# Zero padding taken out of three matmul operands of a convolution and state-space kernel

## The chip, the core and the metric

The kernel is one program on one core of a Trainium2 chip. The metric is the time of one execution on the device in microseconds (us), as the median of several runs. The core has five engines that run side by side and meet at semaphores: TensorE (PE: matmuls; PEld: the loads of its weights), VectorE (DVE), ScalarE (ACT), GpSimd (POOL) and SyncE (SP), which issues most DMA transfers.

## What is computed

Layer 0 takes an image batch of 2 x 256 x 48 x 48. The channels are split into 4 branches, so there are 8 units (2 images x 4 branches) of 64 channels and 2304 pixels. Each unit goes through this, four scan directions at once:

```python
x = x @ in_W                                             # 64 -> 128 channels
x = conv_general_dilated(x, conv_W, (1, 1), 'SAME', feature_group_count=Di, ...)   # depthwise 3x3
x = silu(x + conv_b)
xs = stack([x0, x1, x0[..., ::-1], x1[..., ::-1]], 1)    # x1 is x0 with rows and columns swapped
dbl = einsum('bkdl,kcd->bkcl', xs, x_proj_W)             # 4 + 16 + 16 rows a direction
dts, Bmat, Cmat = split(dbl, [R, R + N], axis=2)
delta = softplus(einsum('bkrl,kdr->bkdl', dts, dt_W) + dt_b)
# then a scan over 2304 steps: h = h * exp(delta * A) + (delta * u) * B; y = sum(h * C)
```

Then come the merge of the directions with a norm and a projection. Layer 1 is attention over 4608 tokens and a mixture of 8 experts, of which each token takes two. The change lies in layer 0, in what comes ahead of the scan.

## The kernel before, in words

The phases run one after the other, each in a block of its own that all engines enter together: `setup_phase`, `norm_phase`, `delta_phase`, `scan_phase`, `merge_phase`, and then layer 1. Only `setup_phase` and `delta_phase` are touched.

`setup_phase` makes the weights. `w_pair` (128 rows) holds two taps of the 3x3 convolution folded into `in_W`, one in rows 0 to 63 and one in rows 64 to 127; `w_one` holds the third tap in rows 0 to 63, and VectorE fills its rows 64 to 127 with zeros (L165). `w_dt` (128 rows, of which rows from 104 on are zero) and `w_dt_lo` (rows 64 to 127 zeroed at L166) are the high and the low part of `dt_W`.

`delta_phase` works unit by unit. The image lies twice in `img`: rows 0 to 63 and, one image row further, rows 64 to 127. The work of TensorE is of three kinds:

- `convolve(unit, t, first, last)` (L414): six matmuls a block of 384 pixels, `w_pair` and `w_one` in turn, all six into the one PSUM tile `ps_c`. VectorE copies `ps_c` out (`take_conv`, L513) before the next block may begin. A float32 matmul stands in the trace as two MATMUL rows with a LDWEIGHTS each.
- `project(g, b)` (L430): one matmul a block, with `w_bc`, into the one PSUM tile `ps_b`. ScalarE and VectorE take it out (`take_block`, L472, L473, L519, L521).
- `expand(g, i)` (L440, L441): for each piece of 512 pixels one matmul with `w_dt` and one with `w_dt_lo` into `ps_a` (three tiles). ScalarE then makes the absolute value (L477) and the exponential (L497) and VectorE three operations (L544, L548, L552).

A unit has two groups `g` (pixels in row order, then in column order), so there are 16 groups of nine pieces `i`. The order is written out by hand: nine convolution blocks and six projections first, and then in each group for each `i` the expansion of piece `i`, the projection of a block of the next group (six of the nine `i`), and half a convolution block of the next unit (three matmuls at `i % 3` of 0 and of 1). The convolution is done by the 13th group, so three groups have none. At the end of a group ScalarE runs three logarithms (L482), and after each first group of a unit a Silu (L463); GpSimd adds and multiplies (L567, L574), and SP stores the result (L369). At its start VectorE clears the images (L524), rows 64 to 127 of `cut` (L526), sets rows 32 to 63 to one (L527), and with a last small memset (L529) releases SP to load the first images (L347).

Of the kernel before, what the change touches and what calls it, by code (L numbers as in the profile page):

```python
# [6 lines left out]
F32 = mybir.dt.float32  # L7
BF16 = mybir.dt.bfloat16
F32R = mybir.dt.float32r
# [11 lines left out]
DM = C // BR  # L21
# [5 lines left out]
HW_ = WC // 2  # L27
STEPS = K * NCH
PAIRS = 2
STACK = 128  # L30
PIECE = 512
SOFT = (4, 12)
WARM = (1, 3, 6, 8, 10, 13, 15)
# [40 lines left out]
def setup_phase(nc, P, w, keep):  # L74

    with ExitStack() as ctx:
# [84 lines left out]
        @block.vector  # L161
        def _(dve):
            dve.wait_ge(exp_done, 1)
            dve.wait_ge(pool_set, 4)
            dve.memset(keep["w_one"][64:128, :, :], 0.0)  # L165
            dve.memset(keep["w_dt_lo"][64:128, :, :].bitcast(F32), 0.0)  # L166
            dve.wait_ge(pool_set, 5)
            dve.tensor_scalar(keep["a_neg"][:, :, :], a_exp[:, :, :], -1.0, None, ALU.mult).then_inc(a_done, 1)

            for dx in range(3):  # L170
                for half in range(2):
                    p = slice(64 * half, 64 * half + 64)
                    dve.tensor_tensor(keep["w_pair"][p, dx, :], in_w2[p, :], conv_taps[p, :, 3 * half + dx], ALU.mult)
                dve.tensor_tensor(keep["w_one"][0:64, dx, :], in_w2[0:64, :], conv_taps[0:64, :, 6 + dx], ALU.mult)
            dve.tensor_reduce(keep["d_sum"][:, :], ds4[:, :], AX.X, ALU.add)
            dve.wait_ge(bc_ps, 1)
            for p in range(PAIRS):
                for k in range(2):
                    d = p + 2 * k
                    for to, at, n in ((N * k, R, N), (2 * N + R * k, 0, R), (4 * N + N * k, R + N, N)):  # L180
                        dve.tensor_copy(keep["w_bc"][:, p, to:to + n], ps_w[:, d, at:at + n])
            dve.wait_ge(dt_cut, 1)
            dve.tensor_tensor(keep["w_dt_lo"][0:64, :, :], dt_raw[0:64, :, :], keep["w_dt"][0:64, :, :].bitcast(F32), ALU.subtract)


def norm_phase(nc, tag, src, dst, keep):
# [96 lines left out]
def delta_phase(nc, P, keep):  # L283
# [4 lines left out]
    with ExitStack() as ctx:  # L288
# [106 lines left out]
        def _(pe):  # L395
            def convolve(unit, t, first, last):
                o = ps_c[:, 0:TT]
                ov = o.rearrange("p (r w) -> p r w", w=W)
                iv = img[unit % 2][:, :].rearrange("p (r w) -> p r w", w=W)
                r0 = t * (TT // W)  # L400
                RB = TT // W
                if first == 0:
                    if t == 0:
                        pe.wait_ge(img_here[unit % 2], 32 * (unit // 2) + 32)
                    pe.wait_ge(c_taken, unit * TPI + t)
                taps = [(dx, one) for dx in (1, 0, 2) for one in range(2)]
                for n in range(first, last):
                    dx, one = taps[n]
                    a, b = max(0, 1 - dx), min(W, W + 1 - dx)
                    if one:  # L410
                        lhs, rows = keep["w_one"][:, dx, :], slice(r0 + 2, r0 + 2 + RB)
                    else:
                        lhs, rows = keep["w_pair"][:, dx, :], slice(r0, r0 + RB)
                    mm = pe.matmul(ov[:, :, a:b], lhs, iv[:, rows, a + dx - 1:b + dx - 1], start=n == 0, stop=n == 5)  # L414
                if last == 6:
                    mm.then_inc(c_full, 1)

            def project(g, b):
# [8 lines left out]
                    pe.wait_ge(lo_done, m)  # L427
                    pe.wait_ge(even_taken, (m + 1) // 2)
                x = xs[u % 3] if p == 0 else xt[u % 2]
                pe.matmul(ps_b[:, 0:TT], keep["w_bc"][:, p, :], x[:, b * TT:b * TT + TT], start=True, stop=True).then_inc(b_full, 1)  # L430

            def expand(g, i):
                n = g * IG + i
# [4 lines left out]
                for r, at, a, b in spans(i):  # L438
                    d = g % PAIRS + 2 * r
                    pe.matmul(ps_a[n % 3][:, a:b], keep["w_dt"][:, d, :], cut[g % 2][:, at:at + b - a], start=True, stop=False)  # L440
                    mm = pe.matmul(ps_a[n % 3][:, a:b], keep["w_dt_lo"][:, d, :], cut[g % 2][:, at:at + b - a], start=False, stop=True)  # L441
                mm.then_inc(a_full, 1)

            for t in range(TPI):
# [61 lines left out]
        def _(dve):  # L506
# [8 lines left out]
            def take_block(g, b):  # L515
# [2 lines left out]
                if m % 2:  # L518
                    dve.tensor_copy(bc[g % 2][:, b * TT:b * TT + TT], ps_b[0:6 * N, 0:TT]).then_inc(odd_taken, 1)  # L519
                at = slice(b * TT, b * TT + TT)  # L520
                dve.tensor_tensor(cut[g % 2][64:104, at], ps_b[0:40, 0:TT], cut[g % 2][0:40, at].bitcast(F32), ALU.subtract).then_inc(lo_done, 1)  # L521

            for k in range(2):
                dve.memset(img[k][:, :], 0.0)  # L524
            for k in range(2):
                dve.memset(cut[k][64:STACK, :].bitcast(F32), 0.0)  # L526
                dve.memset(cut[k][32:64, :].bitcast(F32), 1.0).then_inc(ones_set, 1)  # L527
            dve.wait_ge(ones_set, 2)
            last = dve.memset(mag[0][:, 0:1], 0.0)  # L529
            last.then_inc(cleared, 1)  # L530
            for t in range(TPI):
# [1330 lines left out]
def conv_attn_hybrid_kernel(nc, x, w0, w1, out):  # L1862
# [15 lines left out]
    with ExitStack() as ctx:  # L1878
# [4 lines left out]
        }  # L1883
        scan_shapes = {
            "ones_d": [128, 128], "a_neg": [D, K, N],
            "w_bc": [128, PAIRS, 128], "w_pair": [128, 3, D], "w_one": [128, 3, D],
            "conv_b": [D, 1], "onorm_g": [D, 1], "onorm_b": [D, 1], "out_W": [D, DM], "d_sum": [D, 1],
            "skip": [DM, 1],
        }
# [1 line left out]
        with nc.cleanup_on_exit(), ExitStack() as mamba:  # L1891
# [1 line left out]
            keep |= {name: m.sb(name, shape) for name, shape in scan_shapes.items()}  # L1893
            keep["b_sel"] = m.sb("b_sel", [128, N, 128], F32R)
            keep["w_dt"] = m.sb("w_dt", [STACK, K, D], F32R)
            keep["w_dt_lo"] = m.sb("w_dt_lo", [STACK, K, D], F32R)
            setup_phase(nc, P, w0, keep)
            norm_phase(nc, "norm0", x.rearrange("b c y x -> b c (y x)"), P["xn"], keep)
            delta_phase(nc, P, keep)
# [39 lines left out]
```

## Time and profile before

| what | value |
|---|---|
| median of 3 runs | 6380.88 us (6374.7 to 6394.31) |
| the profiled execution | 6374.7 us |
| its span, first to last instruction | 6372.7 us |
| TensorE clock granted, mean over the span | 0.919 of full speed |
| busy, share of the span | PE 82%, DVE 69%, POOL 66%, ACT 59% |

In the lists of time each row is: start in us, duration in us, engine, line, operation, output <- inputs, shape; and in brackets how long the engine sat idle before it and what released it. Of a matmul the shape is given as weights (rows*columns) and output. Ends of matmuls are modelled, so the distance from one start to the next tells more than a duration. "issue" means that nothing the profile shows was waited for.

### The profile page before, as it was taken

What the parts mean: (1) busy time and instruction counts of PE and PEld (TensorE: products, weight loads), DVE (VectorE), ACT (ScalarE), POOL (GpSimd) and SP (SyncE); (2) the same over time, 40 slices, a digit from 0 to 9 for tenths busy, and PEclk for the clock granted to TensorE, in tenths of its full rate; (3) what the DMA queues carried; (4) which work ended last, traced back from release to release, by engine and by line L of the source; (5) the groups of instructions that cost most, each with busy time, mean ns of one, the idle gap of its engine ahead of it and who ended that gap; (6) DMA issues with size and microseconds to landing.
All of it is one profiled execution on the core that took longest, in us unless ns stands there. A gap on an engine that the chain in (4) does not pass through costs nothing. (4 is left out here: it accounts for less than half of the span.)

```text
span 6372.7 us, 85894 instructions
## 1 busy us (share of the span) xinstructions
PE 5243.1 (82%) x22476; PEld 3559.1 (56%) x22476; DVE 4366.0 (69%) x4451; ACT 3768.5 (59%) x8015; POOL 4197.2 (66%) x2811
## 2 busy tenths in 40 slices
PE   4767489999898998998989999845699999956994
PEld 2333255555555555555555555422389999935773
DVE  2566599999999999999999999865231111154332
ACT  2555578788777887877878788635532222232332
POOL 0455689999998999999999999831034444402441
PEclk8888599999999999999999999967799999975996
DMA  3454477777777777777777777664200000012213
GB/s 90 139 188 177 186 238 249 249 241 249 240 248 243 238 248 236 249 249 239 248 236 249 249 243 249 221 220 159 72 3 0 0 0 0 0 52 90 84 58 109
DMA packets 399677, 1073.47 MB, mean 168 GB/s; under 512 B 51470, under 2 KB 94511, under 8 KB 393600
## 3 DMA queue, kind: packets, MB, share of 16 engines
q1 hardware_dynamic: 387808, 1043.07, 49.6%
q0 software_dynamic: 7584, 20.72, 1.0%
q10 hardware_dynamic: 3840, 4.72, 0.3%
q8 instruction: 160, 2.62, 0.2%
q14 instruction: 285, 2.33, 0.1%
HBM read 883.39 MB, written 184.94 MB: 168 GB/s over the span
## 5 line engine op out<-in xcount | busy, mean ns | idle before, releaser
L912 POOL TENSOR_TENSOR scan_hc<-scan_h,scan_c_rep 128x768 f32<-128x768 f32 x1536 | 2743.3, 1826 | 259.7 <-PE scan_ps_y L743 233.5
L743 PE MATMUL scan_ps_y<-scan_hc,keep_ident 128*128 128x512 f32 (+1 forms) x6144 | 2220.8, 489 | 24.4 <-ACT scan_y L778 21.0
L877 DVE TENSOR_TENSOR_SCAN scan_h<-scan_da,scan_h,scan_ps_p 128x768 f32<-128x768 f32 x896 | 1572.8, 1793 | 0.0
L743 PEld LDWEIGHTS scan_ps_y<-scan_hc,keep_ident 128*128 128x128 f32 x6144 | 1067.9, 190 | 827.7 <-issue 744.1
L834 ACT ACTIVATE scan_da<-scan_dd,layer_a_neg 128x768 f32<-128x768 f32 x1344 | 1208.8, 925 | 186.5 <-DVE scan_h L877 180.3
L795 ACT ACTIVATE scan_warm<-scan_du_t 128x128 f32<-128x128 f32 x4032 | 1243.1, 388 | 2.7 <-PE scan_ps_p L734 2.3
L1254 POOL TENSOR_TENSOR attn_e_lo<-attn_e,attn_e_hi 128x384 fp32r<-128x384 f32 x432 | 437.1, 1012 | 769.0 <-DVE attn_e_hi L1245 769.0
L877 DVE TENSOR_TENSOR_SCAN scan_h<-scan_da,scan_ps_p 128x768 f32<-128x768 f32 x448 | 760.7, 1733 | 2.0 <-ACT scan_da L834 2.0
L856 DVE TENSOR_TENSOR scan_ps_p<-scan_ps_p,scan_dd 128x768 f32<-128x768 f32 x672 | 634.1, 944 | 138.6 <-PE scan_ps_p L726 137.6
L1245 DVE CAST attn_e_hi<-attn_e 128x384 fp32r<-128x384 f32 x432 | 165.3, 383 | 713.4 <-ACT attn_e L1233 713.4
L734 PE MATMUL scan_ps_p<-keep_ident,scan_warm 128*128 128x128 f32 x4032 | 580.2, 281 | 68.4 <-DVE scan_h L877 64.6
L1233 ACT ACTIVATE attn_e<-attn_ps_s 128x384 f32<-128x384 f32 x432 | 212.6, 492 | 692.7 <-PE attn_ps_s L71 692.7
L734 PEld LDWEIGHTS scan_ps_p<-keep_ident,scan_warm 128*128 128x128 f32 x4032 | 444.5, 142 | 212.3 <-issue 136.0
L726 PE MATMUL scan_ps_p<-scan_cut,layer_b_sel 128*128 128x512 f32 x1344 | 433.5, 404 | 155.3 <-DVE scan_h L877 153.2
L726 PEld LDWEIGHTS scan_ps_p<-scan_cut,layer_b_sel 128*128 128x128 f32 x1344 | 218.6, 190 | 338.0 <-DVE scan_h L877 309.6
L906 POOL TENSOR_TENSOR scan_bu<-scan_dd,scan_b_rep 128x768 f32<-128x768 f32 x192 | 350.1, 1824 | 0.0
L567 POOL TENSOR_TENSOR delta_de<-delta_de,delta_du 128x768 f32<-128x768 f32 x96 | 173.2, 1811 | 261.0 <-ACT delta_du L482 261.0
L69 PE MATMUL attn_ps_s<-f_hi,f_lo 128*128 x864 | 293.1, 339 | 2.1 <-DVE attn_t_lo L1241 2.1
L69 PE MATMUL attn_ps_o<-attn_e_hi,attn_t_lo 128*128 128x384 f32 x864 | 291.5, 337 | 3.7 <-POOL attn_e_lo L1254 3.6
L71 PE MATMUL attn_ps_s<-f_hi 128*128 x864 | 293.0, 339 | 0.0
L70 PE MATMUL attn_ps_s<-f_lo,f_hi 128*128 x864 | 291.6, 338 | 0.0
L71 PE MATMUL attn_ps_o<-attn_e_hi,attn_t_hi 128*128 128x384 f32 x864 | 291.6, 337 | 0.0
(285 smaller groups left out, 7375.6 us busy)
## 6 DMA issues: line engine op xcount, KB each, us to landing
scan_c_rep<-bc_dram SPq DMA_DIRECT2D x1536, 384.0 KB, 4.2
scan_dd<-dd_dram SPq DMA_DIRECT2D x96, 768.0 KB, 5.6
scan_b_rep<-bc_dram SPq DMA_DIRECT2D x192, 384.0 KB, 4.9
dd_dram<-delta_de SPq DMA_DIRECT2D x96, 384.0 KB, 6.7
dd_dram<-delta_du SPq DMA_DIRECT2D x96, 384.0 KB, 7.3
y_dram<-scan_y SPq DMA_DIRECT2D x96, 384.0 KB, 4.7
merge_y<-y_dram SPq DMA_DIRECT2D x32, 1152.0 KB, 10.6
delta_img<-xn_dram SPq DMA_DIRECT2D x16, 576.0 KB, 9.7
```

The source lines that it names most:

```text
L69: pe.matmul(out, wl, xh, start=start, stop=False)
L71: return pe.matmul(out, wh, xh, start=False, stop=stop)
L726: mm = pe.matmul(ps_p[place(t) % PR][:, lo:hi], keep["b_sel"][:, n, :], cut[st % 2][:, lo:hi], start=True, stop=True)
L734: mm = pe.transpose(ps_p[place(t) % PR][:, b * 128:b * 128 + 128], warm[w % WR][:, b, :], keep["ident"][:, :])
L743: mm = pe.matmul(ps_y[:, lo:hi], keep["ident"][:, :], hc[t % HR][:, lo:hi], start=n == 0, stop=n == N - 1)
L795: last = act.activation(warm[w % WR][:, b, :], du_t[st % 2][:, b * 128:b * 128 + 128], ACT.Identity, scale=du_t[st % 2][:, at:at + 1])
L834: act.activation(dst, dd[st % 2][:, 0, :], ACT.Exp, scale=keep["a_neg"][:, k, n:n + 1]).then_inc(ex_done, 1)
L856: dve.tensor_tensor(x, x, dd[st % 2][:, 1, :], ALU.mult).then_inc(mult_done, 1)
L877: dve.tensor_tensor_scan(view(h[n]), view(x), view(y), start, ALU.mult, ALU.add).then_inc(scan_done, 1)
L906: pool.tensor_tensor(bu[f % SR][:, :], dd[st % 2][:, 1, :], b_rep[f % SR][:, :], ALU.mult).then_inc(bu_done, 1)
L912: pool.tensor_tensor(hc[t % HR][:, :], h[t % N][:, :], c_rep[t % CR][:, :], ALU.mult).then_inc(hc_done, 1)
L1254: pool.tensor_tensor(e_lo[j % 4][:, :], e[j % 4][:, :], e_hi[j % 4][:, :].bitcast(F32), ALU.subtract).then_inc(lo_done, 1)
```

## The change

`STACK` goes from 128 to 104. `w_one` and `w_dt_lo` shrink to 64 rows, `w_dt` and `cut` to 104; `w_bc` from 128 to 96 columns. The matmuls with `w_one` and `w_dt_lo` read the first 64 rows of the image and of `cut` alone, and the projection writes 96 rows of PSUM. The zero fills of the rows that are gone go too (two small ones in `setup_phase`, two of 64x2304 in `delta_phase`), and with them a wait of VectorE on its own semaphore.

```diff
--- before.py
+++ after.py
@@ -27,7 +27,7 @@
 HW_ = WC // 2
 STEPS = K * NCH
 PAIRS = 2
-STACK = 128
+STACK = 104
 PIECE = 512
 SOFT = (4, 12)
 WARM = (1, 3, 6, 8, 10, 13, 15)
@@ -162,8 +162,6 @@
         def _(dve):
             dve.wait_ge(exp_done, 1)
             dve.wait_ge(pool_set, 4)
-            dve.memset(keep["w_one"][64:128, :, :], 0.0)
-            dve.memset(keep["w_dt_lo"][64:128, :, :].bitcast(F32), 0.0)
             dve.wait_ge(pool_set, 5)
             dve.tensor_scalar(keep["a_neg"][:, :, :], a_exp[:, :, :], -1.0, None, ALU.mult).then_inc(a_done, 1)
 
@@ -171,7 +169,7 @@
                 for half in range(2):
                     p = slice(64 * half, 64 * half + 64)
                     dve.tensor_tensor(keep["w_pair"][p, dx, :], in_w2[p, :], conv_taps[p, :, 3 * half + dx], ALU.mult)
-                dve.tensor_tensor(keep["w_one"][0:64, dx, :], in_w2[0:64, :], conv_taps[0:64, :, 6 + dx], ALU.mult)
+                dve.tensor_tensor(keep["w_one"][:, dx, :], in_w2[0:64, :], conv_taps[0:64, :, 6 + dx], ALU.mult)
             dve.tensor_reduce(keep["d_sum"][:, :], ds4[:, :], AX.X, ALU.add)
             dve.wait_ge(bc_ps, 1)
             for p in range(PAIRS):
@@ -180,7 +178,7 @@
                     for to, at, n in ((N * k, R, N), (2 * N + R * k, 0, R), (4 * N + N * k, R + N, N)):
                         dve.tensor_copy(keep["w_bc"][:, p, to:to + n], ps_w[:, d, at:at + n])
             dve.wait_ge(dt_cut, 1)
-            dve.tensor_tensor(keep["w_dt_lo"][0:64, :, :], dt_raw[0:64, :, :], keep["w_dt"][0:64, :, :].bitcast(F32), ALU.subtract)
+            dve.tensor_tensor(keep["w_dt_lo"][:, :, :], dt_raw[0:64, :, :], keep["w_dt"][0:64, :, :].bitcast(F32), ALU.subtract)
 
 
 def norm_phase(nc, tag, src, dst, keep):
@@ -408,10 +406,10 @@
                     dx, one = taps[n]
                     a, b = max(0, 1 - dx), min(W, W + 1 - dx)
                     if one:
-                        lhs, rows = keep["w_one"][:, dx, :], slice(r0 + 2, r0 + 2 + RB)
+                        lhs, rows, x = keep["w_one"][:, dx, :], slice(r0 + 2, r0 + 2 + RB), iv[0:64]
                     else:
-                        lhs, rows = keep["w_pair"][:, dx, :], slice(r0, r0 + RB)
-                    mm = pe.matmul(ov[:, :, a:b], lhs, iv[:, rows, a + dx - 1:b + dx - 1], start=n == 0, stop=n == 5)
+                        lhs, rows, x = keep["w_pair"][:, dx, :], slice(r0, r0 + RB), iv
+                    mm = pe.matmul(ov[:, :, a:b], lhs, x[:, rows, a + dx - 1:b + dx - 1], start=n == 0, stop=n == 5)
                 if last == 6:
                     mm.then_inc(c_full, 1)
 
@@ -427,7 +425,7 @@
                     pe.wait_ge(lo_done, m)
                     pe.wait_ge(even_taken, (m + 1) // 2)
                 x = xs[u % 3] if p == 0 else xt[u % 2]
-                pe.matmul(ps_b[:, 0:TT], keep["w_bc"][:, p, :], x[:, b * TT:b * TT + TT], start=True, stop=True).then_inc(b_full, 1)
+                pe.matmul(ps_b[0:6 * N, 0:TT], keep["w_bc"][:, p, :], x[:, b * TT:b * TT + TT], start=True, stop=True).then_inc(b_full, 1)
 
             def expand(g, i):
                 n = g * IG + i
@@ -438,7 +436,7 @@
                 for r, at, a, b in spans(i):
                     d = g % PAIRS + 2 * r
                     pe.matmul(ps_a[n % 3][:, a:b], keep["w_dt"][:, d, :], cut[g % 2][:, at:at + b - a], start=True, stop=False)
-                    mm = pe.matmul(ps_a[n % 3][:, a:b], keep["w_dt_lo"][:, d, :], cut[g % 2][:, at:at + b - a], start=False, stop=True)
+                    mm = pe.matmul(ps_a[n % 3][:, a:b], keep["w_dt_lo"][:, d, :], cut[g % 2][0:64, at:at + b - a], start=False, stop=True)
                 mm.then_inc(a_full, 1)
 
             for t in range(TPI):
@@ -518,14 +516,13 @@
                 if m % 2:
                     dve.tensor_copy(bc[g % 2][:, b * TT:b * TT + TT], ps_b[0:6 * N, 0:TT]).then_inc(odd_taken, 1)
                 at = slice(b * TT, b * TT + TT)
-                dve.tensor_tensor(cut[g % 2][64:104, at], ps_b[0:40, 0:TT], cut[g % 2][0:40, at].bitcast(F32), ALU.subtract).then_inc(lo_done, 1)
+                dve.tensor_tensor(cut[g % 2][64:STACK, at], ps_b[0:40, 0:TT], cut[g % 2][0:40, at].bitcast(F32), ALU.subtract).then_inc(lo_done, 1)
 
             for k in range(2):
                 dve.memset(img[k][:, :], 0.0)
             for k in range(2):
-                dve.memset(cut[k][64:STACK, :].bitcast(F32), 0.0)
-                dve.memset(cut[k][32:64, :].bitcast(F32), 1.0).then_inc(ones_set, 1)
-            dve.wait_ge(ones_set, 2)
+                last = dve.memset(cut[k][32:64, :].bitcast(F32), 1.0)
+                last.then_inc(ones_set, 1)
             last = dve.memset(mag[0][:, 0:1], 0.0)
             last.then_inc(cleared, 1)
             for t in range(TPI):
@@ -1883,7 +1880,7 @@
         }
         scan_shapes = {
             "ones_d": [128, 128], "a_neg": [D, K, N],
-            "w_bc": [128, PAIRS, 128], "w_pair": [128, 3, D], "w_one": [128, 3, D],
+            "w_bc": [128, PAIRS, 6 * N], "w_pair": [128, 3, D], "w_one": [DM, 3, D],
             "conv_b": [D, 1], "onorm_g": [D, 1], "onorm_b": [D, 1], "out_W": [D, DM], "d_sum": [D, 1],
             "skip": [DM, 1],
         }
@@ -1893,7 +1890,7 @@
             keep |= {name: m.sb(name, shape) for name, shape in scan_shapes.items()}
             keep["b_sel"] = m.sb("b_sel", [128, N, 128], F32R)
             keep["w_dt"] = m.sb("w_dt", [STACK, K, D], F32R)
-            keep["w_dt_lo"] = m.sb("w_dt_lo", [STACK, K, D], F32R)
+            keep["w_dt_lo"] = m.sb("w_dt_lo", [64, K, D], F32R)
             setup_phase(nc, P, w0, keep)
             norm_phase(nc, "norm0", x.rearrange("b c y x -> b c (y x)"), P["xn"], keep)
             delta_phase(nc, P, keep)
```

VectorE at the start of `delta_phase`, before the change (`delta_cut` is the tile `cut`):

```order
L524 MEMSET delta_img 128x2400 x2
L526 MEMSET delta_cut 64x2304
L527 MEMSET delta_cut 32x2304
L526 MEMSET delta_cut 64x2304
L527 MEMSET delta_cut 32x2304
L529 MEMSET delta_mag 128x1
L513 COPY delta_xs<-delta_ps_c 128x384 x9
```

and the same place with the change:

```order
L522 MEMSET delta_img 128x2400 x2
L524 MEMSET delta_cut 32x2304 x2
L526 MEMSET delta_mag 128x1
L511 COPY delta_xs<-delta_ps_c 128x384 x9
L519 TENSOR_TENSOR delta_cut<-delta_ps_b,delta_cut 40x384
```

Two memsets of 64x2304 are gone between those of the images and the small one that releases SP.

TensorE in the first group of `delta_phase`, before the change, from the last projection of the first six on:

```order
L430 MATMUL delta_ps_b<-delta_xs,layer_w_bc 128x384 x6
L440 MATMUL delta_ps_a<-delta_cut,layer_w_dt 128x512
L441 MATMUL delta_ps_a<-delta_cut,layer_w_dt_lo 128x512
L414 MATMUL delta_ps_c<-delta_img,layer_w_pair 128x384
L414 MATMUL delta_ps_c<-delta_img,layer_w_one 128x384
L414 MATMUL delta_ps_c<-delta_img,layer_w_pair 128x8x47
L440 MATMUL delta_ps_a<-delta_cut,layer_w_dt 128x512
L441 MATMUL delta_ps_a<-delta_cut,layer_w_dt_lo 128x512
L430 MATMUL delta_ps_b<-delta_xt,layer_w_bc 128x384
L414 MATMUL delta_ps_c<-delta_img,layer_w_one 128x8x47
L414 MATMUL delta_ps_c<-delta_img,layer_w_pair 128x8x47
L414 MATMUL delta_ps_c<-delta_img,layer_w_one 128x8x47
```

and with the change:

```order
L428 MATMUL delta_ps_b<-delta_xs,layer_w_bc 96x384 x6
L438 MATMUL delta_ps_a<-delta_cut,layer_w_dt 128x512
L439 MATMUL delta_ps_a<-delta_cut,layer_w_dt_lo 128x512
L412 MATMUL delta_ps_c<-delta_img,layer_w_pair 128x384
L412 MATMUL delta_ps_c<-delta_img,layer_w_one 128x384
L412 MATMUL delta_ps_c<-delta_img,layer_w_pair 128x8x47
L438 MATMUL delta_ps_a<-delta_cut,layer_w_dt 128x512
L439 MATMUL delta_ps_a<-delta_cut,layer_w_dt_lo 128x512
L428 MATMUL delta_ps_b<-delta_xt,layer_w_bc 96x384
```

Nothing is moved on TensorE; the output of the projection has 96 rows. The rows show the outputs only: those of `w_one` and `w_dt_lo` stand between matmuls of 104 or 128 rows as before, and each now has 64 rows of weights.

## Rows read from the trace of the kernel before

**Rows 1.** Stretches of the span: us; busy us (count) of each engine, clock, DMA, GB/s

```profile
99.57:184.00 84.43, 48.47 (x126) 25.04 (x127) 22.07 (x25) 7.55 (x12) 4.10 (x1) 0.77 0.23 56
184.00:768.00 584.00, 385.17 (x964) 210.12 (x962) 377.43 (x606) 339.90 (x515) 348.54 (x188) 0.77 0.48 175
811.00:4100.00 3289.00, 2971.82 (x12566) 1800.18 (x12566) 3161.11 (x2196) 2631.73 (x5729) 3054.82 (x1717) 0.99 0.75 244
```

**Rows 2.** Waits from 184 to 820 us: who <- for whom, total us, times, longest

```profile
ACT delta_mag L477 <- PE delta_ps_a L441: 218.0, 111, 6.5
...
PE delta_ps_c L414 <- DVE delta_xs L513: 91.5, 38, 3.0
...
DVE delta_du L544 <- DMA dd_dram<-delta_du: 41.8, 5, 9.3
```

**Rows 3.** List of time, one turn of the loop in the fifth unit

```profile
504.90 0.55 DVE L513 COPY delta_xs<-delta_ps_c 128x384 f32<-128x384 f32 x1
...
505.50 0.91 PE L414 MATMUL delta_ps_c<-delta_img,layer_w_pair 128*128 128x384 f32 x2 [2.36 <-DVE delta_xs L513]
...
511.19 0.60 ACT L477 ACTIVATE delta_mag<-delta_ps_a 128x512 f32<-128x512 f32 x1 [1.15 <-PE delta_ps_a L441]
...
512.32 0.69 DVE L544 TENSOR_SCALAR delta_du<-delta_ps_e 128x512 f32<-128x512 f32 x1 [0.23 <-ACT delta_ps_e L497]
...
515.38 1.62 PE L414 MATMUL delta_ps_c<-delta_img,layer_w_pair 128*128 128x384 f32 x2 [2.45 <-DVE delta_xs L513]
```

**Rows 4.** List of time, setup and the start of the delta phase

```profile
11.45 0.48 DVE L166 MEMSET layer_w_dt_lo<- 64x512 f32 x1
...
25.12 0.63 ACT L159 ACTIVATE layer_w_dt<-setup_dt_raw 128x512 fp32r<-128x512 f32 x1 [14.24 <-DMA setup_dt_raw<-in_L_conv_dt_W]
...
104.66 1.98 DVE L526 MEMSET delta_cut<- 64x2304 f32 x1 [0.52 <-issue]
...
114.29 0.52 SPq L347 DMA_DIRECT2D delta_img<-xn_dram  x1
...
122.08 1.65 PE L414 MATMUL delta_ps_c<-delta_img,layer_w_pair 128*128 128x384 f32 x2 [37.77 <-DMA delta_img<-xn_dram]
```

**Rows 5.** TensorE in the expert phase at full clock, one matmul with 40 rows

```profile
6001.40 0.38 PE L1729 MATMUL moe_ps_x<-keep_ident,moe_xg 128*128 128x128 f32 x2
6001.71 0.18 PEld L1759 LDWEIGHTS moe_ps_y<-keep_rows,moe_sel 40*128 40x128 f32 x1 [0.16 <-issue]
6001.71 0.38 PE L1759 MATMUL moe_ps_y<-keep_rows,moe_sel 40*128 40x256 f32 x1
6002.02 0.39 PE L1764 MATMUL moe_ps_y<-keep_w_lo,moe_h_hi 128*128 x1
6002.24 0.28 PE L1765 MATMUL moe_ps_y<-keep_w_hi,moe_h_lo 128*128 x1
6002.36 0.28 PE L1766 MATMUL moe_ps_y<-keep_w_hi,moe_h_hi 128*128 x1
```

**Rows 6.** The same phase at its first tile, at half clock

```profile
5906.71 0.78 PE L1737 MATMUL moe_ps_h<-keep_rows,moe_sel 40*128 40x512 f32 x1 [0.18 <-issue]
5907.56 0.79 PE L1742 MATMUL moe_ps_h<-keep_w_lo,moe_x_hi 128*128 x1
5908.14 0.63 PE L1743 MATMUL moe_ps_h<-keep_w_hi,moe_x_lo 128*128 x1
5908.57 0.63 PE L1744 MATMUL moe_ps_h<-keep_w_hi,moe_x_hi 128*128 x1
```

**Rows 7.** Two convolution blocks ahead of the first group

```profile
128.41 0.91 PE L414 MATMUL delta_ps_c<-delta_img,layer_w_pair 128*128 128x384 f32 x2 [0.65 <-DVE delta_xs L513]
...
133.14 0.91 PE L414 MATMUL delta_ps_c<-delta_img,layer_w_pair 128*128 128x384 f32 x2 [0.65 <-DVE delta_xs L513]
```

**Rows 8.** Length of a group, and a store that a later group waits for

```profile
516.93:556.68 39.75, 28.35 (x69) 15.81 (x68) 23.82 (x40) 23.46 (x35) 25.42 (x13) 0.76 0.59 201
```

**Rows 9.** List of time, first VectorE operation of the group after the next

```profile
565.76 0.69 DVE L544 TENSOR_SCALAR delta_du<-delta_ps_e 128x512 f32<-128x512 f32 x1 [7.76 <-DMA dd_dram<-delta_du]
```

## What was predicted before the changed kernel ran

> **What bounds the kernel now.** I read first the stretches of the span, to see which stage the change touches and what limits it; then the waits of that stage; then its list of time, one turn of the loop after the other; and last, in another phase, the only matmuls whose weights have few rows, since the change makes more of these.
>
> The scan takes 3289 us and has none of the changed operations [rows 1]. The delta phase is 84 us of start and 584 us of groups. No engine is full there: in the 584 us TensorE is busy 385, VectorE 377, GpSimd 349 and ScalarE 340 us. So it is bound by a ring of waits, and the waits say which: ScalarE waits 218 us in 111 places for the expansion on TensorE, TensorE 92 us in 38 places for VectorE's copy of a convolution block, and VectorE 42 us in 5 places for a store [rows 2].
>
> One turn of the ring serves three pieces and one convolution block [rows 3]. VectorE copies ps_c at 504.90; TensorE starts the next block at 505.50 and works on without a gap that anybody else causes until the expansion is out; ScalarE, idle 1.15 us, takes it at 511.19; VectorE, idle 0.23 us, takes that at 512.32, and two operations later copies ps_c again; TensorE starts the next block at 515.38. The turn is 9.88 us, and 5.7 of them (505.50 to 511.19) are matmuls in a row: pair, one, pair, expand high and low, project, one, pair, one, expand high and low. What these take longer, the turn takes longer.
>
> **The change part by part, setup.** Two small memsets go, the second of them 0.48 us. VectorE waits later for the cut weights, and ScalarE sits 14.24 us idle for their load [rows 4]. That load hides the memsets: 0. Lost cover would cost nothing, since work is removed.
>
> **Start of the delta phase.** Two memsets of 64x2304 go, each 1.98 us with 0.52 us ahead of it (one of the two stands in the rows): 5.0 us. SP's first image load stands right behind the last memset (114.29), and TensorE waits 7.8 us for it to start at 122.08 [rows 4]. Nothing else holds that load, so everything from there on is 5.0 us earlier: -5.0. The wait that goes with them was for VectorE's own memsets: 0. Below it cannot be worth less than the 1.98 us twice; the gap of 0.5 us stands ahead of the memsets that stay too, so I take it whole.
>
> **Fewer rows of weights.** By itself a matmul of 40 rows takes what one of 128 takes: its 0.38 us are those of its neighbour with 0.39 [rows 5]. But look at the starts. In that stretch matmuls of 256 columns follow each other every 0.12 us (6002.24 to 6002.36). The one with 40 rows starts at 6001.71, and its weight load starts then too, not before; the next starts at 6002.02: 0.31 us, 0.19 too many. The one after that comes 0.22 later, 0.10 too many: its weights could not be loaded ahead. And the two transposes of 128 columns in front took 0.31 us where two at the same pitch of 0.1 would have taken some 0.2: 0.1 too many. So one matmul with few rows between matmuls with 128 costs 0.40 us, 0.2 for going in and 0.2 for coming out. At half clock (1.2 GHz) the way out alone costs 0.42 and 0.15 more than the pitch of 0.43 [rows 6]; with the way in I put the visit at 0.8 us.
>
> The Trainium skill has the mechanism: in "TensorEngine Tiling (Array Packing)", section "Tiling Modes", a change of tiling mode drains the engine, and a contraction of up to 64 rows is the case for row tiling. The trace agrees with 0.40 us a visit. The skill also has what speaks for the edit: "TensorE: Matmul & The Clock Gate", section "LDWEIGHTS (loading the stationary operand)", says that a load of few rows takes as long as one of 128, so that rows are free either way; by that alone the sum would be the -5.0 us of the memsets.
>
> Before, every matmul of the delta phase has 128 rows. Now w_one and w_dt_lo have 64, and w_pair, w_dt (104 rows, which I take as full) and w_bc have not. Visits: 48 blocks x 3 = 144, and 160 of w_dt_lo (16 groups x 10 pieces, since one piece in nine is split); 304 x 0.4 = 122 us more of TensorE's time at full clock, 243 at half. How much is on the path:
>
> - The nine blocks ahead of the groups run one by one, copy and matmuls in turn, every 4.73 us [rows 7]. A block has five changes inside (the way out of the last falls into the wait for the copy): 9 x 5 x 0.2 = +9.0.
> - A regular turn has nine changes between 505.50 and 511.19 (two in the first half block, two around the low part, four in and around the second half block, one into the last low part; the way out of the last is behind what ScalarE waits for): 9 x 0.2 = 1.8 us. There are two such turns in each of the 13 groups that convolve: +46.8.
> - The third turn spans the end of the group, where ScalarE's logarithms and in every second group a Silu cover a part of the first half block; but it runs mostly at half clock (the pair at 515.38 takes 1.62 us and not 0.91 [rows 3]). Five changes stay on the path at 0.4: +2.0 a group, +26.
> - The three last groups only expand. Their wait for a store takes a part. I put +1.5 each: +4.5.
> - The wait for a store gives back. The group after next starts on VectorE at 565.76, 48.8 us after GpSimd began to fill what has to be stored (516.93) [rows 8, 9]. With groups longer by 5 us the store is done in time. Of the five such waits three lie in groups that convolve, and only what goes beyond the wait for ScalarE is won; I put that at 3.3 us each: -10.
>
> **Narrower projection.** A load of 96 columns and not 128 is shorter by a quarter at most, two for each projection, and hidden behind the matmul before it where there is one: 0, at best -3 in all.
>
> **The clock** of the delta phase is 0.77 on average [rows 1], so it falls and rises all the time. The array pauses more between matmuls now. I count nothing for it; if it fell such that half of what runs at full clock in a turn ran at half, that would be near +50 us over the phase. It is the open end of my range, upwards.
>
> **Sum.** -5.0 + 9.0 + 46.8 + 26 + 4.5 - 10 = +71. The profiled execution took 6374.7 us (2.0 us outside its span), so that one would be at 6446; it is 6.2 below the median of 6380.9, and the median is what I predict: 6452.
>
> **Rivals.**
>
> 1. Rows are free: the neighbours of the 40-row matmul lose time because of something of the expert phase. For it: its group of matmuls waits on a semaphore of its own. Against: time is lost behind it too, where nothing is waited for, and in both kinds of place where such a matmul stands [rows 5, 6]. Then only the memsets count: 6376, within what a measurement can tell from no change (0.3%, 19 us).
> 2. The changes cost what I say, but the ring has slack that I have overlooked, above all the stores: a group of 39.75 us has 12 stores behind one another, so that TensorE's time comes from waiting. Then the half of the ring's cost is left: about 6410. Against: VectorE waits for a store in 5 of 16 groups only.
> 3. Faster: fewer rows could let a low part's weights load beside a running matmul, and so give back some 0.1 us of the load that every first matmul shows, 304 times 0.1 = 30 us, decided by whether the weight load of a 64-row matmul starts before its neighbour ends. With the memsets: 6346. Against: the 40-row load at 6001.71 starts with its matmul and not before [rows 5].
> 4. The clock: the pauses hold the array at half clock for most of the phase: about 6510.
>
> **How the numbers follow.** Forecast, with its own range 6425 to 6480: 0.55. Rival 4, or a part of it: 0.17. Rival 2: 0.15. Rival 1: 0.10. Rival 3: 0.03. The range of 6398 to 6515 leaves out rivals 1 and 3 and some of rival 4's upper end, under 2 in 10. Slower by over 0.3% is the forecast, rival 4 and most of rival 2: 0.87; no change is rival 1: 0.10; faster: 0.03.
>
> **What would show it.** TensorE's first convolution matmul would start near 117 us and not at 122. Blocks ahead of the groups would follow each other every 5.7 us and not 4.73; were it still 4.73, rows are free. In the list of time the weight load of w_one would start with its matmul and not before it, and the same for the w_pair after it. A regular turn would take 11.7 us. The stretch from the first expansion to the start of the scan would grow by about 67 us, the waits for the store would go from five to two, and the scan would keep its 3289 us within a few us. A changed mean clock in the 584 us would move the sum by rival 4. A scan that moves by over 10 us would prove my account incomplete.

## The result, and the profile after

The changed kernel takes 6648.17 us (median of 4 runs, 6641.79 to 6654.31) against 6382.38 us of the kernel before (median of 4). The ratio is 1.0414, with a 95% interval of 1.0395 to 1.0435. It is slower, as forecast, but by 266 us and not by 71: outside the range of 6398 to 6515. The profiled execution has a span of 6658.7 us, 286 us more than before.

The stages of the changed kernel, in the columns of [rows 1] (us; busy us and count of PE, PEld, DVE, ACT, POOL; clock; DMA share; GB/s):

```profile
99.73:207.00 107.27, 84.37 (x108) 26.97 (x108) 12.59 (x13) 2.93 (x2) 4.08 (x1) 0.50 0.18 44
207.00:1048.00 841.00, 708.26 (x981) 250.49 (x980) 386.35 (x614) 350.04 (x524) 347.48 (x187) 0.50 0.33 121
1091.00:4380.00 3289.00, 2974.44 (x12572) 1802.64 (x12572) 3163.30 (x2197) 2637.30 (x5733) 3059.01 (x1718) 0.99 0.76 244
```

The scan does in 3289 us what it did before (12,572 matmuls, and 12,566 in as long a stretch in [rows 1]). The scan starts 280 us later than before (VectorE's first memset in it at 1075.03 and not 795.27), so all but some 6 us of the 286 are lost in the delta phase. Its granted clock is 0.50 from its first to its last matmul, where the mean was 0.77; the two levels are 0.50 (1.2 GHz) and 1.00 (2.4 GHz). TensorE is busy 708 us in the groups and not 385.

The start of the delta phase, list of time:

```profile
109.35 0.53 SPq L345 DMA_DIRECT2D delta_img<-xn_dram  x1
...
117.34 1.65 PE L412 MATMUL delta_ps_c<-delta_img,layer_w_pair 128*128 128x384 f32 x2 [32.86 <-DMA delta_img<-xn_dram]
118.92 0.50 PEld L412 LDWEIGHTS delta_ps_c<-delta_img,layer_w_one 64*128 64x128 f32 x2 [1.08 <-issue]
118.92 1.65 PE L412 MATMUL delta_ps_c<-delta_img,layer_w_one 64*128 64x384 f32 x2
120.49 0.50 PEld L412 LDWEIGHTS delta_ps_c<-delta_img,layer_w_pair 128*128 128x128 f32 x2 [1.08 <-issue]
...
127.41 1.65 PE L412 MATMUL delta_ps_c<-delta_img,layer_w_pair 128*128 128x384 f32 x2 [0.65 <-DVE delta_xs L511]
```

SP issues the first image load 4.9 us earlier and the first matmul stands at 117.34 and not 122.08 [rows 4]: at this point the fills gave what was predicted. But each weight load of a new kind starts with its matmul, 1.08 us idle before it, and the blocks follow each other every 10.07 us (117.34 to 127.41) and not every 4.73 [rows 7].

One turn of the ring in the groups, as in [rows 3]:

```profile
655.33 1.65 PE L412 MATMUL delta_ps_c<-delta_img,layer_w_pair 128*128 128x384 f32 x2 [1.78 <-DVE delta_xs L511]
...
656.91 1.65 PE L412 MATMUL delta_ps_c<-delta_img,layer_w_one 64*128 64x384 f32 x2
...
668.91 0.60 ACT L475 ACTIVATE delta_mag<-delta_ps_a 128x512 f32<-128x512 f32 x1 [5.24 <-PE delta_ps_a L439]
...
670.03 0.69 DVE L541 TENSOR_SCALAR delta_du<-delta_ps_e 128x512 f32<-128x512 f32 x1 [4.33 <-ACT delta_ps_e L495]
...
673.33 0.50 PEld L412 LDWEIGHTS delta_ps_c<-delta_img,layer_w_pair 128*128 128x128 f32 x2 [2.29 <-DVE delta_xs L511]
```

The turn is 18.00 us and was 9.88; the matmuls in a row take 13.58 of it (655.33 to 668.91) and took 5.69. ScalarE waits 5.24 us for them and not 1.15.

The waits of the changed kernel from 100 to 1200 us (who <- for whom, total us, times, longest):

```profile
ACT delta_mag L475 <- PE delta_ps_a L439: 439.1, 132, 7.2
DVE delta_du L541 <- ACT delta_ps_e L495: 402.4, 91, 8.3
...
PE delta_ps_c L412 <- DVE delta_xs L511: 73.6, 46, 1.9
```

The 218 us that ScalarE waited for the expansion [rows 2] have become 439. No wait of VectorE for a store is left; before, there were five, of 41.8 us together.

### The profile page after: what moved, and what is told of

It reads as the page before. It is cut to its first block and busy times, and to the rows that moved or that the text cites. A ratio compares the mean times of both kernels' runs of the same rounds, so it can differ in the third digit from the quotient of the medians.

```text
span 6658.7 us, 85890 instructions
## 1 busy us (share of the span) xinstructions
PE 5605.3 (84%) x22476; PEld 3602.7 (54%) x22476; DVE 4369.6 (66%) x4447; ACT 3780.6 (57%) x8015; POOL 4200.4 (63%) x2811
## 5 line engine op out<-in xcount | busy, mean ns | idle before, releaser
L541 DVE TENSOR_SCALAR delta_du<-delta_ps_e 128x512 f32<-128x512 f32 x144 | 99.0, 688 | 402.4 <-ACT delta_ps_e L495 402.4
L475 ACT ACTIVATE delta_mag<-delta_ps_a 128x512 f32<-128x512 f32 x144 | 85.8, 596 | 439.1 <-PE delta_ps_a L439 439.1
L412 PE MATMUL delta_ps_c<-delta_img,layer_w_pair 128*128 128x376 f32 (+1 forms) x288 | 234.5, 918 | 106.4 <-DVE delta_xs L511 73.6
```

Of the source, the lines that this page charges most:

```text
L412: mm = pe.matmul(ov[:, :, a:b], lhs, x[:, rows, a + dx - 1:b + dx - 1], start=n == 0, stop=n == 5)
```

## The experiments

A time from a single run has no interval; the kernel before, beside these runs, lay between 6368 and 6395 us. For the clock I read the nine blocks ahead of the groups, since nothing but TensorE and VectorE's copy sets their pace. In the rows below from 135 to 160 us the columns are those of [rows 1]. A row of VectorE's copy gives in brackets how long VectorE waited for the block; that wait and the 0.56 us of the copy together are the distance between two blocks. I call a gap in TensorE's work at a change of row count, or at a wait, a stop.

**What part of the change does it.** All but the 64-row matmuls:

```diff
-            "w_bc": [128, PAIRS, 6 * N], "w_pair": [128, 3, D], "w_one": [DM, 3, D],
+            "w_bc": [128, PAIRS, 6 * N], "w_pair": [128, 3, D], "w_one": [128, 3, D],
-            keep["w_dt_lo"] = m.sb("w_dt_lo", [64, K, D], F32R)
+            keep["w_dt_lo"] = m.sb("w_dt_lo", [STACK, K, D], F32R)
```

> All of the change but the 64-row matmuls: the fills of cut are gone, w_dt and w_dt_lo have 104 rows, the projection 96 columns, w_one keeps 128 rows. Every theory in which the 64-row matmuls do the harm: 5 us faster than before (first convolution matmul near 117 us), at most 8, clock of the delta phase 0.77 as before. If the narrower projection or the shifted addresses of the tiles do part of the harm, it is slower than before by over 20 us.

Measured: 6379.01 us against 6376.69, ratio 1.0004 (0.9995 to 1.0014). So neither the narrow projection nor the moved addresses do harm, and the 64-row matmuls make the whole loss. But the 5 us that I had forecast for the fills did not come through either. With the projection at 128 columns:

```diff
-                pe.matmul(ps_b[0:6 * N, 0:TT], keep["w_bc"][:, p, :], ...
+                pe.matmul(ps_b[:, 0:TT], keep["w_bc"][:, p, :], ...
```

> The two fills of cut gone and 104 rows in w_dt and w_dt_lo, but the projection with 128 columns as before and w_one with 128 rows. If the narrower projection swallowed the 5 us of the fills in the first run of this study, this one is 4 to 6 us faster than before (ratio about 0.9992). If the 5 us are lost between the clock and the waits for stores in the groups, it is level with before too (1.000, within 0.001).

Measured: 1.0001 (0.9991 to 1.0010). The projection is not what swallowed them. In the profile of the first of these two kernels, and then in that of the kernel before, the second group (from GpSimd's first addition to that of the next group) reads

```profile
212.41:254.83 42.42, 30.65 (x70) 16.71 (x69) 24.54 (x40) 23.50 (x35) 25.41 (x14) 0.74 0.55 193
...
216.59:253.87 37.28, 25.89 (x70) 14.48 (x69) 24.19 (x40) 23.46 (x35) 25.44 (x14) 0.82 0.61 214
```

A start that is 4.2 us earlier (212.41 and not 216.59) was lost again in one group that ran longer at half clock. In none of the five profiles of kernels that lose the fills at no loss in the whole (these two, and three with grouped taps further down) does the scan start earlier than in the kernel before: VectorE's first memset there stands at 797.91, 800.88, 795.77, 797.93 and 795.50 us, and before at 795.27. So what the start gains is lost inside the delta phase each time; that the clock's coming and going does it was not shown.

Then w_one alone at 64 rows, and w_dt_lo alone, each in the kernel before:

```diff
+            "w_bc": [128, PAIRS, 128], "w_pair": [128, 3, D], "w_one": [DM, 3, D],
```

> The kernel before, with w_one alone cut to 64 rows (144 visits, 5 changes of row count in each block ahead of the groups and 6 in a turn). Theory A (a change of row count stops the array, and the stops hold the clock down): blocks ahead of the groups 10.1 us apart at half clock; a turn about 1.0 us under the changed kernel's 18.0; in all some 210 to 240 us slower than before. Theory B (matmuls of 64 rows as such do not hold the clock up, the stops cost only themselves): the same in the blocks, so this run alone does not part them. If each change only cost 0.2 us at an unchanged clock: 40 us slower.

```diff
+                    mm = pe.matmul(ps_a[n % 3][:, a:b], keep["w_dt_lo"][:, d, :], cut[g % 2][0:64, at:at + b - a], start=False, stop=True)
```

> The kernel before, with w_dt_lo alone cut to 64 rows (160 visits, 4 changes in a turn, none in the blocks ahead of the groups). Both theories: those blocks at 4.73 us and full clock as before. Theory A: the groups have 4 stops in a turn and not 9, the clock goes down in part, 60 to 120 us slower. Theory B: one matmul in eight of a turn has 64 rows, so the clock should stay near 0.77 and the price be that of the stops, about 30 us.

Measured: 6505.73 us (129 more than before) with blocks 10.07 us apart, and 6393.59 us (17 more) with blocks 4.73 us apart. The first row is of the 64-row w_one, the second of the 64-row w_dt_lo, the third gives the groups of the latter:

```profile
135.00:160.00 25.00, 23.70 (x31) 7.52 (x31) 1.12 (x2) 0.00 (x0) 0.00 (x0) 0.50 0.00 1
135.00:160.00 25.00, 21.66 (x66) 11.73 (x64) 2.79 (x5) 2.21 (x1) 4.12 (x1) 1.00 0.23 69
180.20:815.00 634.80, 444.20 (x970) 214.56 (x968) 379.53 (x608) 345.68 (x518) 369.59 (x199) 0.76 0.47 171
```

Theory A was wrong on both sizes. In w_dt_lo, 160 visits leave the groups' clock at 0.76 and cost 17 us, not 60 to 120 (theory B, with some 30 us and a clock near 0.77, was nearer); and w_one alone costs 129 and not over 210. The two parts alone make 146 us; together they make 266. They reinforce each other. That fits a clock near the edge between its levels, but no run follows it there.

**Stops or rows.** The changed kernel with 72 rows in place of 64:

```diff
-                        lhs, rows, x = keep["w_one"][:, dx, :], slice(r0 + 2, r0 + 2 + RB), iv[0:64]
+                        lhs, rows, x = keep["w_one"][:, dx, :], slice(r0 + 2, r0 + 2 + RB), iv[0:72]
```

> The changed kernel with 72 rows in place of 64 in w_one and w_dt_lo (8 rows of zeros). Theory A, with a border at 64 rows: no stops, weight loads ahead of their matmuls again, 5 us faster than before. Theory B (few rows keep the clock down, no matter where): 72 of 128 is nearly 64 of 128, so the clock falls to 0.5 and the run is about 150 to 200 us slower than before, without the 0.3 us at each change.

Measured: 6401.5 us, 25 more than before, blocks 4.75 us apart after a first one at half clock. A weight load of 72 rows starts ahead of its matmul again (133.27 and 133.59). The first row is VectorE's copy of a block, the second the stretch of the groups:

```profile
136.98 0.56 DVE L513 COPY delta_xs<-delta_ps_c 128x384 f32<-128x384 f32 x1 [4.19 <-PE delta_ps_c L414]
```

```profile
180.70:819.00 638.30, 436.49 (x970) 231.73 (x968) 379.48 (x608) 343.80 (x518) 369.63 (x199) 0.70 0.46 169
```

So the stops come with 64 rows and not with 72: with 72 the blocks keep their old pace. Neither theory has the 25 us: A said that it would be 5 us faster, B over 150 slower. The clock of the groups was 0.70, below the 0.77 of before.

Next, stops without few rows: 128 rows, and each matmul of a block waits for the one before it.

```diff
+                    if n:
+                        pe.wait_ge(step, steps[0])
                     mm = pe.matmul(ov[:, :, a:b], lhs, iv[:, rows, a + dx - 1:b + dx - 1], start=n == 0, stop=n == 5)
+                    if n < 5:
+                        mm.then_inc(step, 1)
+                        steps[0] += 1
```

> The kernel before with all its 128 rows, but each matmul of a convolution block waits for the one before it to end (a semaphore of TensorE's own), so the array stops five times a block without any change of row count. Theory A: the clock of the blocks ahead of the groups falls to half, blocks near 10 us apart, and the whole is 150 us or more slower than before. Theory B: full clock, each stop costs some 0.2 to 0.3 us, blocks 5.7 to 6.2 us apart, about 50 us slower in all.

And few rows without stops: nine 64-row matmuls a block, one a tap.

```diff
-                taps = [(dx, one) for dx in (1, 0, 2) for one in range(2)]
+                taps = [(dx, y) for dx in (1, 0, 2) for y in range(3)]
...
+                    lhs, rows = keep["w_nine"][:, y, dx, :], slice(r0 + y, r0 + y + RB)
+                    mm = pe.matmul(ov[:, :, a:b], lhs, iv[0:64, rows, a + dx - 1:b + dx - 1], start=n == 0, stop=n == 8)
```

> The kernel before, with nine 64-row matmuls a block in place of three of 128 and three of 64 rows with padding; w_dt_lo keeps 128 rows. No change of row count inside a block ahead of the groups, and all its matmuls have 64 rows. Theory A: those blocks run at full clock, 9 x 0.32 x 2 + 0.9 = 6.6 us apart. Theory B: at half clock, about 12.4 us apart.

With stops and 128 rows (first two lines) and with nine 64-row matmuls (last two):

```profile
143.03 0.56 DVE L519 COPY delta_xs<-delta_ps_c 128x384 f32<-128x384 f32 x1 [5.81 <-PE delta_ps_c L417]
135.00:160.00 25.00, 21.30 (x48) 6.91 (x47) 2.23 (x4) 0.00 (x0) 0.00 (x0) 1.00 0.00 1
```

```profile
159.24 0.56 DVE L507 COPY delta_xs<-delta_ps_c 128x384 f32<-128x384 f32 x1 [11.82 <-PE delta_ps_c L408]
135.00:160.00 25.00, 23.60 (x37) 11.81 (x37) 1.16 (x3) 0.00 (x0) 0.00 (x0) 0.50 0.00 1
```

The stops kept full clock: 6.36 us a block, 0.33 us for each of five stops, 6431.72 us in all (60 more than the run of before beside it). The nine matmuls had no stop, TensorE was busy 23.6 of 25 us, and yet the clock was half: 12.37 us a block, 6700.02 us in all. My theory A, that stops do it, fell with both, and with it the reading that a TensorE without gaps is at full clock.

But theory B, that 64-row matmuls as such do it, failed on the next one, the changed kernel with grouped taps:

```diff
-                taps = [(dx, one) for dx in (1, 0, 2) for one in range(2)]
+                taps = [(dx, one) for one in range(2) for dx in (1, 0, 2)]
```

> The changed kernel with the six taps of a block in another order: three w_pair, then three w_one. Same matmuls, one change of row count inside a block and not five, 5 in a turn and not 9. Theory A (stops hold the clock down): blocks ahead of the groups at full clock in 4.73 + 0.2 = 4.9 us; groups some 60 to 120 us slower than before. Theory B (rows hold it down): half of the matmuls of a block still have 64 rows, so the blocks stay at half clock, about 8.9 us apart (10.07 less 4 changes of 0.3).

Measured: 6461.7 us, and the blocks at full clock, 4.93 us apart:

```profile
135.40 0.56 DVE L511 COPY delta_xs<-delta_ps_c 128x384 f32<-128x384 f32 x1 [4.37 <-PE delta_ps_c L412]
135.00:160.00 25.00, 21.66 (x62) 10.51 (x60) 2.79 (x5) 2.21 (x1) 4.09 (x1) 1.00 0.25 74
```

The same six matmuls that ran at half clock in turn run at full clock when grouped, with one change of kind inside the block and not five. That change costs 4.93 - 4.73 = 0.20 us, the size predicted.

**Few rows and stops together.** The new theory C: few rows in use weaken what holds the clock up and stops weaken it further; theory D: it is the 64-row form itself. Three runs part them. Nine matmuls with 72 rows, nine with 128 rows (64 of them zeros) as the control, and stops with 72 rows in w_one:

```diff
+                    mm = pe.matmul(ov[:, :, a:b], lhs, iv[0:72, rows, a + dx - 1:b + dx - 1], start=n == 0, stop=n == 8)
```

> As the run with nine 64-row matmuls a block, but with 72 rows (8 rows of zeros). After the runs so far two theories stand. Theory C: few rows in use weaken what holds the clock up, and stops weaken it further, whatever the count of rows is. Theory D: it is the 64-row form itself (with its own mode of the array) that does not hold the clock up. C: the blocks ahead of the groups stay at half clock, 12.4 us apart as with 64 rows. D: full clock, about 6.7 us apart, and some 230 us less in all than with 64 rows.

```diff
+                    mm = pe.matmul(ov[:, :, a:b], lhs, iv[0:128, rows, a + dx - 1:b + dx - 1], start=n == 0, stop=n == 8)
```

> The control: nine matmuls a block, each with 128 rows of which 64 hold zero weights. All theories: full clock, 9 x 0.64 + 0.9 = 6.7 us a block ahead of the groups. If it stays at half clock, the number of matmuls or the longer block does it, or zero weights do, and not the rows addressed.

```diff
+                        lhs, rows, x = keep["w_one"][:, dx, :], slice(r0 + 2, r0 + 2 + RB), iv[0:72]
```

> The kernel before with w_one cut to 72 rows and a stop ahead of each matmul of a block by TensorE's own semaphore. No 64-row matmul and no change of mode, but fewer rows and five stops a block at once. Theory C: half clock as in the changed kernel, blocks 9.5 to 10.5 us apart, some 130 us slower than before. Theory D: full clock and 6.4 us as with 128 rows and stops.

Measured, a copy and the stretch from 135 to 160 us each: nine of 72 rows, 6621.36 us in all;

```profile
159.41 0.56 DVE L508 COPY delta_xs<-delta_ps_c 128x384 f32<-128x384 f32 x1 [11.82 <-PE delta_ps_c L409]
135.00:160.00 25.00, 23.45 (x36) 11.72 (x36) 1.33 (x3) 0.00 (x0) 0.00 (x0) 0.50 0.00 1
```

nine of 128 rows, 6437.26 us;

```profile
143.26 0.56 DVE L508 COPY delta_xs<-delta_ps_c 128x384 f32<-128x384 f32 x1 [6.08 <-PE delta_ps_c L409]
135.00:160.00 25.00, 22.39 (x69) 12.40 (x68) 2.23 (x4) 0.00 (x0) 0.00 (x0) 1.00 0.00 0
```

stops with 72 rows, 6511.5 us, blocks 10.73 us apart:

```profile
152.12 0.56 DVE L519 COPY delta_xs<-delta_ps_c 128x384 f32<-128x384 f32 x1 [10.17 <-PE delta_ps_c L417]
135.00:160.00 25.00, 23.01 (x29) 7.22 (x29) 1.11 (x2) 0.00 (x0) 0.00 (x0) 0.50 0.00 1
```

For the clock of the blocks all three go with C, and the two on which C and D differ go against D. The blocks were 0.2 us longer than my upper end in the last. For the blocks that start with w_pair there are now all four corners: 128 rows without stops, full clock (before); 128 with stops, full; 72 without, full; 72 with stops, half. Neither alone does it there, both do. And with only few rows in every matmul no stop is needed. The control says that neither nine matmuls a block nor zero weights do it: with zero weights in 64 of 128 rows the clock stayed at full. It does not part two readings of "rows in use": in those 64 rows the weights were zero, but the image still streamed through them. Whether the rows addressed count or the data in them, no run shows. Nor are the 64-row form and 72 rows alike in all: nine matmuls of 72 rows took 79 us less in the whole than nine of 64, where theory D had some 230 and C nothing.

**Where the rest comes from in the groups.** With grouped taps, w_dt_lo at 104, 72 or 64 rows. The edit of the first:

```diff
+                    mm = pe.matmul(ps_a[n % 3][:, a:b], keep["w_dt_lo"][:, d, :], cut[g % 2][:, at:at + b - a], start=False, stop=True)
```

> The changed kernel with the taps grouped (three w_pair, then three w_one of 64 rows) and w_dt_lo at 104 rows, so that only the convolution has 64-row matmuls and changes twice a block. With the taps grouped and w_dt_lo at 64 rows it was 90 us slower than before. Theory C and D: the blocks ahead of the groups at full clock, 4.93 us apart; the groups with less loss of clock than 0.64, 20 to 60 us slower than before. If it is still 90 us slower, w_dt_lo has no part in it.

and of the second:

```diff
+                    mm = pe.matmul(ps_a[n % 3][:, a:b], keep["w_dt_lo"][:, d, :], cut[g % 2][0:72, at:at + b - a], start=False, stop=True)
```

> Grouped taps with w_one at 64 rows, w_dt_lo at 72 rows: no change of mode around the low part, but as few rows. If the stops around w_dt_lo made the 94 us between 64 and 104 rows: within 15 us of before. If the fewer rows did: 60 to 90 us slower than before and a clock of the groups near 0.64.

Measured: 6369.6 us (4 less than before beside it, where I had 20 to 60 more) and 6406.32 us (25 more), after 6461.7 us (90 more) with 64 rows. The groups of the three, with 104, 72 and 64 rows:

```profile
180.80:789.00 608.20, 393.87 (x970) 192.57 (x968) 379.78 (x608) 341.22 (x518) 369.07 (x199) 0.77 0.48 176
```

```profile
180.80:820.00 639.20, 443.19 (x965) 219.33 (x963) 378.51 (x606) 342.10 (x516) 366.00 (x198) 0.69 0.45 167
```

```profile
180.80:879.00 698.20, 530.37 (x970) 232.07 (x968) 380.66 (x608) 345.83 (x518) 369.00 (x199) 0.64 0.42 155
```

The clock goes 0.77, 0.69, 0.64. Timed over more runs, 104 rows turn out level with before (below), so of the 90 us with 64 rows the fewer rows alone make some 25, and the 64-row form with its stops (72 to 64) some 65. These are differences of single runs, and the kernel before differs by up to 27 us between runs, so the split is rough; that both have a part is what the clock and the length of the three stretches show too. My expectation, within 15 us of before or 60 to 90 more, did not have the mixed case.

**Is there a faster kernel?** The grouped order was timed, with w_one at 64 rows and at 128:

> The kernel with grouped taps, w_one at 64 rows and w_dt_lo at 104 once more, timed. One look gave 4.5 us less than before. Theory C with the clock held: two stops a block cost 0.2 us in 4.9, the fills give 5 us; between level and 6 us faster, ratio 0.999 to 1.000.

> Grouped taps with w_one at 128 rows and w_dt_lo at 104, fills gone: no stop and no 64-row matmul anywhere. Theory C: the order alone changes nothing, so as the run without the fills, level with before (ratio 0.9995 to 1.0010). If grouping itself brings something, such as a first half block of another length ahead of what ScalarE waits for, it is as fast as the run with 64 rows or 2 to 5 us faster than that.

Measured: 1.0003 (0.9993 to 1.0012) and 0.9998 (0.9989 to 1.0007). The 6369.6 us of the single run were luck: the median of 11 runs of that kernel is 6384.57. None of the versions tried beats the kernel before by what can be measured; the fills are gone without harm as long as the clock holds, but for no gain.

## Why the prediction was wrong, by its own steps

- **Setup: 0, start: -5.0.** The first matmul was 4.7 us earlier, as forecast. As a term of the whole time it did not come through: the kernels that only lose the fills are level with before (1.0004 and 1.0001).
- **What one change of row count costs.** 0.2 us at full clock, from the expert phase [rows 5]; 0.20 in the grouped blocks. At half clock 118.92 to 120.49 is 1.57 us where the kernel before had 1.28 between the same kinds (the two lines below, 123.53 to 124.81): 0.3, and the prediction had 0.4 [rows 6]. Right in kind, and near in size. By "TensorEngine Tiling (Array Packing)" of the Trainium skill, "Tiling Modes", a change of mode drains the engine. This case agrees: a block with one change to 64 rows takes 4.93 us and not 4.73, and with 72 rows there is no such stop (4.75). That the stop is a change of mode is the page's account; the runs show only its cost and its border.

```profile
123.53 1.49 PE L414 MATMUL delta_ps_c<-delta_img,layer_w_one 128*128 128x384 f32 x2
...
124.81 1.06 PE L414 MATMUL delta_ps_c<-delta_img,layer_w_pair 128*128 128x376 f32 x2
```

- **Nine blocks: +9.0.** Measured +46.5: from the first matmul to VectorE's ninth copy 90.1 us (117.34 to 207.45) and before 43.6 (122.08 to 165.73). Of the 5.3 us more in a regular block five changes at 0.3 are 1.5; the other 3.8 are six matmuls at 1.28 and not 0.64 us.
- **A regular turn: +1.8.** Measured +8.1 (18.00 - 9.88). Nine changes at 0.3 are 2.7; about 5.2 of the 7.9 us in the row of matmuls are the clock.
- **The 13 groups: +46.8 and +26**, which is 5.6 a group. From the first addition of the first group to that of the thirteenth they took 670.8 us (282.95 to 953.74), 55.9 each, where before it was 37.8: 18.1 more a group, +217 over twelve.
- **The store's wait: -10.** I had two of the five waits left, but it went altogether, since the groups grew by 18 and not by 5.6 us. How much of the 41.8 us that gave back was not measured. The last three groups, put at +4.5, lost nothing: 95.4 us to the last group's first addition, and before 97.2. Two of those waits had lain there.
- **The clock: nothing, at most +50.** This is the step that failed: the clock stood at 0.50 for the whole phase. I took the mean clock as given, and bounded its fall by a guess of half a turn, though [rows 3] already shows the same pair of matmuls at 0.91 us and, ten microseconds later, at 1.62: a clock on the edge. Half clock for most of the phase was rival 4, priced at 6510. Its place was right and its price was not: every matmul on the path doubles, in the blocks too. Its mechanism was half right: it blamed the pauses, and the runs show that pauses alone leave the clock up (128 rows with stops, 1.00), while few rows and stops together, or few rows in every matmul, bring it down. An estimate after the fact, with what the changed trace shows: blocks 9 x 3.8 = 34; two turns a group at 5.2, and a third one, at half clock in part already before, at some 3 (a guess), by 13 = 174; with the changes at 0.3 (9 x 1.5 + 13 x 3 x 2.7 = 119) and -5 for the fills that is some +320, against +280 measured at the start of the scan. It leaves out the 41.8 us of waits for stores that are gone. The bound of a clock that comes and goes is the clock that stays down, worked out over the whole path.
- **A reading.** VectorE copies ps_c four operations after 512.32 and not two. No term of the sum rests on it.

In the blocks ahead of the groups TensorE was busy 23.6 of 25 us at half clock with nine 64-row matmuls a block, and 21.3 of 25 us at full clock with 128 rows and stops. The Trainium skill, "TensorE: Matmul & The Clock Gate", section "What's actually happening", says that a monitor sets the clock by how busy TensorE has been recently. By the busy column alone this case does not follow it; the rows in use count here too.

## What to carry to other kernels

Padding the contraction of a matmul (the rows that it sums over) with zeros can be free where cutting it is dear. Here a matmul of 64 rows took as long as one of 128 (1.65 us each at half clock), each change between the two stopped TensorE for 0.2 to 0.3 us, and fewer rows in use let the clock fall to half. Before shortening operands in a phase whose granted clock already moves between its two levels, price the phase at half clock throughout, and make that the upper end. If short operands must stay, group them: the order of six matmuls alone decided between 4.93 and 10.07 us a block.

## What was not expected of the hardware

- The granted clock depends on how many rows the matmuls address: nine matmuls of 64 or 72 rows a block, 0.50; nine of 128 rows with zero weights in 64 of them, 1.00.
- In the blocks ahead of the groups, short stops alone left it at 1.00 (five of 0.33 us in 6.36), and 72 rows in every second matmul left it at 1.00; both together gave 0.50.
- The price of few rows is not a sum of parts: 129 us for w_one, 17 for w_dt_lo, 266 for the whole change.

What stays open: how rows and stops are weighed against each other, whether it is the rows addressed or the data in them that count, and why the removed fills bring nothing in the median though their 5 us stand at the start of the phase.
